# Reordering ScalarE's and the DMA queue's work in the head loop of a two-layer transformer kernel

## What was changed

On ScalarE the copies out of `ps_a` and `ps_b` move from the end of the slot in which TensorE filled the bank to the start of the slot after it, ahead of `keep_max` and of the exponentials; the copy of the outputs (`yq`) moves ahead of them too, within its slot. On VectorE `rotary` and the second `low` come one slot later. On the DMA queue the second store of a front comes a slot later, and the loads (`fill`) are issued ahead of the stores (`spread`) of the same slot. The rows of `NORM` and `WRITE` get slots of their own.

```diff
-        ... ROOT, NORM = ..., -30, (-28, -28, -26, -26)
-        STATS, LAST_ROOT, WRITE = (32, 34, 40, 42), 43, (46, 48, 50, 52)
+        ... ROOT, NORM = ..., -30, (-28, -27, -26, -25)
+        STATS, LAST_ROOT, WRITE = (32, 34, 40, 42), 43, (45, 47, 49, 51)
@@ SyncE
-                    if front_at(n, 11) is not None:
-                        spread(front_at(n, 11), 0)
-                    if front_at(n, 15) is not None:
-                        spread(front_at(n, 15), 1)
                     if front_at(n, 19) is not None:
                         fill(2 * front_at(n, 19))
                     if front_at(n, 23) is not None:
                         fill(2 * front_at(n, 23) + 1)
+                    if front_at(n, 11) is not None:
+                        spread(front_at(n, 11), 0)
+                    if front_at(n, 16) is not None:
+                        spread(front_at(n, 16), 1)
@@ ScalarE
-                    if turned(n) is not None:
-                        keep_max(turned(n))
-                    if BACK <= n < NHEADS + BACK:
-                        exps(n - BACK, (0, 1))
                     if n >= 12 and n % QUAD == 2 and (n - 14) // QUAD < NQUADS:
                         ...
                         act.activation(yq[:], ps_y[:], ACT.Copy).then_inc(s_yc, 1)
-                    if front_at(n, 9) is not None:
-                        high(front_at(n, 9), 0)
-                    if front_at(n, 11) is not None:
-                        weigh(front_at(n, 11))
+                    if front_at(n, 10) is not None:
+                        high(front_at(n, 10), 0)
+                    if front_at(n, 12) is not None:
+                        weigh(front_at(n, 12))
                     if front_at(n, 13) is not None:
-                        high(front_at(n, 13), 1)
-                    if front_at(n, 12) is not None:
-                        keep_values(front_at(n, 12))
-                    if front_at(n, 1) is not None:
-                        keep(front_at(n, 1), 0)
+                        keep_values(front_at(n, 13))
+                    if front_at(n, 14) is not None:
+                        high(front_at(n, 14), 1)
+                    if front_at(n, 2) is not None:
+                        keep(front_at(n, 2), 0)
+                    if front_at(n, 3) is not None:
+                        keep(front_at(n, 3), 1)
+                    if front_at(n, 0) is not None:
+                        features(front_at(n, 0))
+                    if turned(n) is not None:
+                        keep_max(turned(n))
+                    if BACK <= n < NHEADS + BACK:
+                        exps(n - BACK, (0, 1))
                     if front_at(n, 2) is not None:
                         square(front_at(n, 2), 0)
-                        keep(front_at(n, 2), 1)
                     if front_at(n, 3) is not None:
                         square(front_at(n, 3), 1)
-                    if front_at(n, -1) is not None:
-                        features(front_at(n, -1))
@@ VectorE
-                    if front_at(n, 12) is not None:
-                        rotary(front_at(n, 12))
+                    if front_at(n, 13) is not None:
+                        rotary(front_at(n, 13))
...
-                    if front_at(n, 13) is not None:
-                        low(front_at(n, 13), 1)
+                    if front_at(n, 14) is not None:
+                        low(front_at(n, 14), 1)
```

More of the change, by code:

```diff
@@ L1387, in raw @@
             return raw_k[f % 2] if a else raw_q
-        GATHER, MIX, ROOT, NORM = (-52, -45, -44, -37), (-44, -39, -36, -31), -30, (-28, -28, -26, -26)
-        STATS, LAST_ROOT, WRITE = (32, 34, 40, 42), 43, (46, 48, 50, 52)
+        GATHER, MIX, ROOT, NORM = (-52, -45, -44, -37), (-44, -39, -36, -31), -30, (-28, -27, -26, -25)
+        STATS, LAST_ROOT, WRITE = (32, 34, 40, 42), 43, (45, 47, 49, 51)
         SLOTS_ALL = range(GATHER[0], H * (B - 1) + WRITE[-1] + 1)
```

## What the kernel has to compute

```python
scale = HD ** (-0.5)                       # H = 16 heads, HD = 16
q_c = einsum(xh, W_DQ, W_UQ); q_c_norm = rms_norm(q_c, q_norm_w)
q = concatenate([q_c_norm, q_c_norm @ W_QR.T])
kv = einsum(xh, W_DKV, W_UKV); k_c, v_c = kv[..., :HD], kv[..., HD:]
k = concatenate([rms_norm(k_c, k_norm_w), xh @ W_KR.T])
attn = softmax(q @ k.T * scale + causal)
out = (attn @ v_c) @ W_O.T
x = layernorm(x + out)
```

## Where the time went without the edit

| what | value |
|---|---|
| time, median of 3 runs | 1809.42 us (1807.58 to 1809.5) |
| the profiled execution's own time, and its span | 1814.03 us, 1812.3 us |
| busy in the span: PE, DVE, ACT, POOL | 89%, 66%, 56%, 25% |
| 1300 to 1400 us: busy PE, DVE, ACT, POOL | 85.37, 82.97, 68.07, 65.07 us of 100 |
| same stretch: granted TensorE clock, share of the DMA engines | 0.99, 0.80 |
| shift rows (L1474): 28 of them issued between 1170.6 and 1540.3 us | 13.7 us from one to the next |
| shift rows, issue to landing, least / median / most | 2.8 / 6.6 / 8.3 us |
| shift rows on the chain of waits, 1160 to 1550 us | 5 pieces, 8.28, 7.17, 6.41, 6.74 and 7.00 us |

### Profiler output for the unedited kernel

The page is one execution under the profiler, slowest core; times in us unless marked ns, Lnnn a source line. Parts: engine busy times, 40 slices in busy tenths (PEclk is TensorE's granted clock), DMA queues, the critical chain, the costliest instruction groups (busy, mean ns, idle before and its releaser), DMA issues. The chain is left out here.

```text
span 1812.3 us, 30068 instructions
## 1 busy us (share of the span) xinstructions
PE 1611.6 (89%) x9060; PEld 1115.0 (62%) x9061; DVE 1202.1 (66%) x4134; ACT 1021.6 (56%) x2544; POOL 454.7 (25%) x843
## 2 busy tenths in 40 slices
PE   6899999999999999978688875888888888899996
PEld 4667676767676767654577643655555554466665
DVE  1797878787878888827444455678778677234245
ACT  1676767676767676624233363566667666652430
POOL 1000101010101010101444275556666453200001
PEclk9999999999999999989799987899999999999998
DMA  5211111111111111120244427677887678000000
GB/s 107 72 30 47 41 47 42 48 42 47 40 48 36 49 40 36 36 93 1 85 134 135 111 76 144 120 135 129 136 130 125 117 118 137 1 7 18 18 24 30
DMA packets 82623, 128.35 MB, mean 71 GB/s; under 512 B 14640, under 2 KB 40704, under 8 KB 82352
## 3 DMA queue, kind: packets, MB, share of 16 engines
q1 hardware_dynamic: 71232, 100.11, 26.6%
q0 software_dynamic: 9664, 25.93, 6.4%
q10 hardware_dynamic: 1584, 0.55, 0.2%
HBM read 73.59 MB, written 35.65 MB: 60 GB/s over the span
## 5 line engine op out<-in xcount | busy, mean ns | idle before, releaser
L416 ACT ACTIVATE c_probs<-c_probs,a_negmax 128x128 f32<-128x128 f32 (+3 forms) x512 | 279.7, 550 | 0.0
L2030 DVE CUSTOM_DVE_ANT_0 a_junk<-a_ps_score,c_mask 128x128 f32<-128x128 f32 (+3 forms) x512 | 220.3, 486 | 54.5 <-PE a_ps_score L1660 48.5
L421 ACT ACTIVATE c_probs<-a_ps_trans 128x512 f32<-128x512 f32 (+1 forms) x256 | 124.7, 487 | 215.1 <-PE a_ps_trans L334 214.2
L1880 ACT ACTIVATE c_probs<-a_ps_st 128x384 f32<-128x384 f32 (+1 forms) x384 | 188.7, 525 | 91.9 <-PE a_ps_st L1682 89.2
L476 DVE CUSTOM_DVE_ANT_0 c_probs<-a_ps_score,c_mask 128x128 f32<-128x128 f32 (+3 forms) x512 | 219.7, 485 | 20.2 <-PE a_ps_score L318 19.2
L334 PE MATMUL a_ps_trans<-c_ident,c_probs 128*128 128x128 f32 x1280 | 188.8, 278 | 17.7 <-DVE c_probs L493 16.0
L334 PEld LDWEIGHTS a_ps_trans<-c_ident,c_probs 128*128 128x128 f32 x1280 | 147.6, 142 | 87.1 <-issue 39.3
L1682 PE MATMUL a_ps_st<-a_qs,a_ks 128*128 128x512 f32 (+3 forms) x512 | 148.4, 363 | 46.5 <-ACT c_probs L1880 35.2
L539 POOL TENSOR_SCALAR a_rstd<-a_mv 128x4 f32<-128x4 f32 x8 | 1.8, 230 | 705.8 <-DVE a_mv L506 705.8
L317 PE MATMUL a_ps_score<-a_kh,a_qs 128*128 128x128 f32 (+3 forms) x512 | 167.5, 351 | 7.7 <-issue 5.2
L493 DVE TENSOR_SCALAR c_probs<-c_probs,a_recip 128x128 f32<-128x128 f32 (+3 forms) x512 | 164.3, 385 | 4.5
(11 more groups left out here) (274 smaller groups left out, 3151.1 us busy)
## 6 DMA issues: line engine op xcount, KB each, us to landing
a_qs<-a_qlow SPq DMA_DIRECT2D x128, 128.0 KB, 2.2
bounce<-a_words SPq DMA_DIRECT2D x64, 256.0 KB, 2.1
a_qs<-bounce SPq DMA_DIRECT2D x128, 128.0 KB, 5.7
a_ks<-bounce SPq DMA_DIRECT2D x128, 128.0 KB, 6.2
slot_out<-m_y SPq DMA_DIRECT2D x80, 128.0 KB, 1.7
a_xT<-in_xT SPq DMA_DIRECT2D x8, 512.0 KB
c_X<-in_x SPq DMA_DIRECT2D x8, 512.0 KB
token_rows<-c_X SPq DMA_DIRECT2D x8, 512.0 KB, 5.7
```

Source lines behind the costliest of these rows:

```text
L416: act.activation(at, at, ACT.Exp, scale=-1.0, bias=negmax[:, n % 4, i:i + 1], accum_out=rowsum[:, n % 4, i:i + 1]).then_inc(s_exp, 1)
L421: act.activation(probT[:, n % 4, TGCOL[grp]:TGCOL[grp] + TGLEN[grp]], ps_trans[(3 * n + grp) % 2][:, 0:TGLEN[grp]], ACT.Copy).then_inc(s_p ...
L1880: act.activation(probT[:, r8, col:col + width], ps_st[item % 2][:, 0:width], ACT.Exp).then_inc(s_stc, 1)
L2030: dve.tensor_tensor_reduce(out=junk[:, to:to + keys], in0=ps_score[g][:, at:at + keys], in1=C.mask[:, L - keys:L], scale=-1.0, scalar=3.0e ...
```

## Timing with the edit

Run time went down by 1.5%.

The changed kernel takes 1781.54 us (median of four runs, 1777.3 to 1784.65) against 1808.5 us for the kernel before beside it. The ratio is 0.9849, 95% interval 0.9824 to 0.9874: 27 us, or 1.5%, faster. The profiled executions span 1812.3 and 1778.8 us.

The account below looks back on a forecast made before the run. TensorE was taken as the nearest bound, busy 85 us of 100, mostly missing time to waits for ScalarE. The terms 23 - 9 + 3 = 17 us took 1809 to about 1792 us, range 1777 to 1811.

Parts of the forecast that it names:

- The outputs' copy: +23 us: In the head loop, copying outputs ahead of two exponentials removes nearly all of TensorE's 23.0 us of waits: 23 us gained.
- the rebate: At the shift rows, shorter slots meet later rows, so some 9 us of the outputs' gain is given back.
- The front's copies: 3 us: Of TensorE's 28.4 us waiting for exponentials to free banks, 3 us go, since VectorE no longer waits at the rotation.
- The way to the other side: Front copies delay 32 rows and some 30 first exponentials by 0.6 us: 37 us lost against 23, about 1823; slower 0.15.

## Afterwards

### Why the prediction was right in direction and range, and too small

**The outcome and its cause.** The kernel became 1.5% faster (ratio 0.9849, 0.9824 to 0.9874), 27 us, where 17 us was forecast, inside the range of 1777 to 1811 us. The main cause is the new order of the DMA queue, loads ahead of the stores of the same slot and the second store behind the shift row (the small transfer of row maxima that TensorE needs for its exponents). It brings 0.4% by itself and is what lets the rest pay:

| parts in the kernel | with the old order of the queue | with the new order |
|---|---|---|
| ScalarE as before | 1 | 0.9962 |
| outputs' copy first | 1.0031 | 0.9911 |
| front's copies first in the next slot | 1.011 | 0.9912 * |
| both | 1.0096 * | 0.9862; changed kernel 0.9849 |

Ratios to the kernel before, each uncertain by 0.2% to 0.4%. A star marks kernels that also hold the new slots of the normalisation rows; in the last cell putting those slots back made no difference (0.9862, 0.9825 to 0.99, against 0.9849). With the order of the queue put back alone, the changed kernel took 1822 us, 2.5% more: that is more than the whole gain. With the old order and ScalarE's new one, the issue of 14 of 32 rows started at most 0.6 us after that of one of the loads (the transfers that bring queries and keys of a later quad), and TensorE waited 34.9 us for rows; in the changed kernel it is 1 row and 18.4 us.

Taken step by step (queue, then outputs' copy, then front's copies) the parts are worth about 7, 9 and 9 us; the sum that was forecast had 0, 14 and 3 us for them. That 17 us came out inside the range is in part luck: one term was too large and two were too small.

**The outputs' copy: +23 us.** The prediction said that with the copy first nearly all of the 23 us of waits go, and 9 us come back at the shift row. The waits went wherever the copy was first, but with that change alone the kernel was 0.3% slower (1.0014 to 1.0047) and its loop, from the first scores to the last, as long as before, 434.8 against 435.1 us. This is the step that failed: it took the waits, less what comes back at the rows, for a gain in time. What came back as waits was about as forecast: those for the row rose from 9.2 to 16.0 us and those for the maxima from 2.2 to 4.6 us, 9.2 us together, since the row is a chain beside TensorE's work (transposed maxima, copy, transfer behind nine others) that a shorter slot meets sooner. The term that was left out is TensorE's own work, which was taken to last as long as before: it was busy 15.0 us longer for the same products, and that ate the rest. Its granted clock was 0.94 instead of 0.96, as 48.7 us of the loop instead of 33.7 us were at the lower of its two levels. A score product of 128x384 took 522 ns at the lower level and 338 ns at the higher one in the kernel before, and by these two the 15.0 us more at the lower level cost some 5 us, an estimate; where the other 10 us of longer work come from is open. With the queue's new order added, the copy is worth 0.5% (0.9962 to 0.9911), some 9 us: the waits for the row are 6.7 us against 5.9 us without the copy, and TensorE is busy 11.8 us longer.

**The order of the queue.** The prediction saw that the loads no longer stand behind a store that held the queue 2.87 us, and used it only to make the rebate smaller. Two things were missing. First, the start of the loop: there the first loads stood behind a store of the next group of heads, TensorE waited 9.1 us for them, and with the queue's order alone the stretch up to the first scores shrank from 69.1 to 61.8 us, which is about that kernel's whole 0.4%. That wait was in the profile of before, ahead of the stretch that was summed. Second, ScalarE's and VectorE's later copies write the parts that the stores send a slot later, so with the old order the stores, the loads and the row behind them are all later as well; that is the kernel of 1822 us.

On how rows queue: the Trainium skill, DMA: Bandwidth & Descriptors, section Two DMAs through the same engine are not ordered, says that within one queue of a DMA engine descriptors start in order. The traces are in line with it: in the changed kernel with the queue's old order a shift row was issued 0.47 us after the last of nine loads, and TensorE, waiting for it, went on 8.7 us after the issue, while the last two rows of the changed kernel, with no loads left, landed in 2.9 and 1.8 us. No run tells the order in the queue from the load on the DMA engines, which the loads also bring.

**The front's copies: 3 us.** The prediction said that moving the copies which prepare the next eight heads leaves the exponentials' chain about as long and gives 3 us, as VectorE no longer stands 40.8 us at the rotation ahead of the next maxima. That wait did go, but not to that effect: TensorE's waits for maxima were 2.2 us before and are 3.5 us in the changed kernel. What fell are its waits until an exponential has freed a bank, from 29.4 to 14.1 us in the loop. With the new order of the queue the move is worth 0.5% (0.9911 to 0.9862), about 9 us, and with the outputs' copy left behind the exponentials 0.5% as well (0.9962 to 0.9912): three times the term. With the old order of the queue it costs 1.1% (1826 us).

**The way to the other side.** It was named as front copies ahead of the copy of the maxima making rows late, for 1823 us. The size and the place (TensorE waiting for late rows) are those of the kernel with the queue's old order: 1822 us, 34.9 us of waits for the row. But what makes the row late there is the old order of the queue, with the store that holds it, and not the 0.6 us on ScalarE, which the changed kernel has too.

**What isn't settled.** The two halves of the queue's change, loads first and the second store one step later, weren't tried apart. How much of each result is waits and how much is TensorE's slower work was read from single executions; of the 31.0 us by which the queue's old order lengthens the changed kernel's loop, 16.7 us are longer work, for which the slower clock is a sufficient but untested reason. The 9.9 us by which the profiled executions differ before the change acts is taken for scatter and isn't counted.

### What to carry to other kernels

A wait of the busiest engine is worth its length only if nothing else arrives just behind it and the engine's own work doesn't take longer: look at what the same engine waits for next, and follow that chain, here an 8 KB transfer behind eight of 128 KB, before adding the waits up, and compare busy time and granted clock as well as waits. When an engine's work moves later, ask which queue, issued in order, holds a transfer that waits for it and what stands behind that transfer. Read the loop's first iterations too; a queue that stalls on the next batch's store delays the first loads once, and here that was some 7 to 8 of 27 us.

### What the hardware showed

Waits of TensorE came together with a slower clock. In the changed kernel with the queue's old order, waits for the shift row of 34.9 us in the loop (up to 4.9 us each) came with a mean granted clock of 0.91, and the same products kept TensorE busy 387.3 us; in the changed kernel, with 18.4 us of those waits, it was 370.6 us at 0.96. In one such place the granted clock was 1.00 while TensorE was busy 3.75 us of 5, the end of the stretch spent waiting, and 0.59 in the next 5 us, a mixture of its levels of 2.4 and 1.2 GHz. The Trainium skill, TensorE: Matmul & The Clock Gate, section What's actually happening, has a gate that sets the clock by how busy the engine has recently been, and the traces agree as far as they go; that a given wait caused a given fall was not tested by itself.

What the slower clock costs can be read from the same product at either level. In the kernel before, a score product of 128x384 took 522 ns on average between 1131.3 and 1141.3 us, at a granted clock of 0.50, and 338 ns between 1145 and 1155 us, at 1.00. In the changed kernel with the queue's old order 83.6 us of the loop were at the lower level, in the changed kernel 35.5 us. The 48.1 us between them cost 17 us by those two products, an estimate, and TensorE was in fact busy 16.7 us longer. For the outputs' copy alone the same estimate gives 5 of 15.0 us, so there the clock isn't the whole reason.
